# Cross-scan layers: part of an image's finish moved to its second turn, small blocks folded, y copied by block

## What was changed

In both cross layers, z, SiLU and shift of an image go to the end of the image's own second turn, and the tables of tile numbers of all side steps are rewritten. The skip products of both orders become one, done in the second turn. The 64-row second block of the finish (y_b, gate_b, sq_b) is laid out as 128 x 512, so that its centring is one round and not two. y is copied block by block, each block as its last fold is done, and each block's first fold of the next image waits for its own block only. At a turn's end the next turn's first B row is loaded ahead of its first C row. Weights and set-up follow the new layout (two more small loads).

```diff
-FINISH = {("z", 0): (0, 1), ("z", 1): (2, 3), ("shift", 0): (12, 13), ("cent", 0): (14, 16), ("cent", 1): (18, 20),
-          ("var", 0): (23, 25), ("out", 0): (27, 29)}
-PREPARE = [{("u", 0): (5, 6), ("u", 1): (8, 9), ("bc", 0): (10, 11), ("dt", 0): (22, 24), ("dt", 1): (30, 31),
-            ("dt", 2): (32, 33), ("sum", 0): (34, 35), ("u", 2): (36, 37), ("sum", 1): (39, 40), ("sum", 2): (42, 43)},
-           {("u", 0): (4, 5), ("u", 1): (7, 8), ("bc", 0): (10, 11), ("dt", 0): (14, 16), ("dt", 1): (18, 20),
-            ("dt", 2): (22, 24), ("u", 2): (26, 27), ("sum", 0): (28, 29), ("sum", 1): (31, 32), ("sum", 2): (36, 37)}]
-ACT_SOFTPLUS = [{("exp", 0): 28, ("log", 0): 29, ("one", 0): 30, ("less", 0): 31, ("relu", 0): 33, ("exp", 1): 36,
-                 ("log", 1): 37, ("one", 1): 38, ("less", 1): 39, ("exp", 2): 39, ("log", 2): 40, ("relu", 1): 41,
-                 ("one", 2): 41, ("less", 2): 42, ("relu", 2): 44},
-                {("exp", 0): 21, ("log", 0): 22, ("one", 0): 23, ("less", 0): 24, ("relu", 0): 26, ("exp", 1): 27,
-                 ("log", 1): 28, ("one", 1): 29, ("less", 1): 30, ("relu", 1): 32, ("exp", 2): 33, ("log", 2): 34,
-                 ("one", 2): 35, ("less", 2): 36, ("relu", 2): 38}]
-POOL_GAP = [{29: 0, 36: 1, 39: 2}, {22: 0, 28: 1, 34: 2}]
+FINISH = [{("cent", 0): (1, 3), ("cent", 1): (4,), ("var", 0): (10, 11), ("out", 0): (15, 16)},
+          {("z", 0): (36, 37), ("z", 1): (38, 39), ("shift", 0): (43, 44)}]
+PREPARE = [{("u", 0): (6, 7), ("u", 1): (8, 9), ("bc", 0): (12, 13), ("dt", 0): (17, 18), ("dt", 1): (20, 21),
+            ("dt", 2): (23, 24), ("u", 2): (25, 26), ("sum", 0): (28, 30), ("sum", 1): (33, 35), ("sum", 2): (38, 40)},
+           {("u", 0): (3, 4), ("u", 1): (5, 6), ("bc", 0): (8, 9), ("dt", 0): (11, 12), ("dt", 1): (14, 15),
+            ("dt", 2): (17, 18), ("u", 2): (19, 20), ("sum", 0): (22, 24), ("sum", 1): (27, 29), ("sum", 2): (32, 34)}]
+ACT_SOFTPLUS = [{("exp", 0): 23, ("log", 0): 24, ("one", 0): 25, ("less", 0): 26, ("relu", 0): 28, ("exp", 1): 29,
+                 ("log", 1): 30, ("one", 1): 31, ("less", 1): 32, ("relu", 1): 34, ("exp", 2): 35, ("log", 2): 36,
+                 ("one", 2): 37, ("less", 2): 38, ("relu", 2): 40},
+                {("exp", 0): 17, ("log", 0): 18, ("one", 0): 19, ("less", 0): 20, ("relu", 0): 23, ("exp", 1): 24,
+                 ("log", 1): 25, ("one", 1): 26, ("less", 1): 27, ("relu", 1): 29, ("exp", 2): 30, ("log", 2): 31,
+                 ("one", 2): 32, ("less", 2): 33, ("relu", 2): 35}]
+POOL_GAP = [{24: 0, 30: 1, 36: 2}, {18: 0, 25: 1, 31: 2}]
 ACT_SIDES = ("u", "bc", "dt", "sum", "z", "cent", "var")
-SILU_AT, RSTD_AT, Y_AT, ADD_AT = 10, 29, 3, 33
+SILU_AT, RSTD_AT, Y_AT, ADD_AT = 43, 16, 1, 21
 SKIP_AT = (1, 2, 3)
+CROSS_SKIP_AT = (0, 1, 2)
...
                 for g in range(GROUPS):
                     if g + 1 < GROUPS:
-                        load_b(number * GROUPS + g + 1, turn.r, g + 1)
-                        load_c(number, number * GROUPS + g + 1, turn.r, g + 1)
+                        load_b(number, number * GROUPS + g + 1, turn.r, g + 1)
+                        load_c(number * GROUPS + g + 1, turn.r, g + 1)
                     else:
-                        load_c(turn.next, turn.next * GROUPS, turn.next_order, 0)
-                        load_b(turn.next * GROUPS, turn.next_order, 0)
+                        load_b(turn.next, turn.next * GROUPS, turn.next_order, 0)
+                        load_c(turn.next * GROUPS, turn.next_order, 0)
...
                 elif kind == "shift":
                     pe.wait_ge(silued, 2 * turn.done_image + 2)
-                    rows, parts = C, [(w_ob_a[:, :], gate_a[:, s]), (w_ob_b[:, :], gate_b[0:BLK, s])]
+                    rows, parts = C, [(w_ob_a[:, :], gate_a[:, s]), (w_ob_b[quarter(i), :], gate_b[quarter(i), 0:HALF])]
                 elif kind == "cent":
-                    pe.wait_ge(y_out, 6 * turn.done_image + 6)
+                    pe.wait_ge(y_out, 5 * turn.done_image + 5)
                     if j == 0:
-                        parts = [(cent_w[:, :], y_a[:, s]), (less_w[0:BLK, :], y_b[0:BLK, s])]
+                        parts = [(cent_w[:, :], y_a[:, s]), (less_w[quarter(i), :], y_b[quarter(i), 0:HALF])]
                     else:
-                        rows, parts = BLK, [(less_w[:, 0:BLK], y_a[:, s]), (cent_w[0:BLK, 0:BLK], y_b[0:BLK, s])]
+                        folded = True
+                        parts = [[(less_w[:, 0:BLK], y_a[:, t]) for _, t in halves()],
+                                 [(cent_w[quarter(h), quarter(h)], y_b[quarter(h), 0:HALF]) for h in range(2)]]
                 elif kind == "var":
-                    wait_side(pe, turn.use(("cent", 1), 1))
-                    parts = [(mean_w[:, :], sq_a[:, s]), (mean_w[0:BLK, :], sq_b[0:BLK, s])]
+                    wait_side(pe, turn.use(("cent", 1), 0))
+                    parts = [(mean_w[:, :], sq_a[:, s]), (mean_w[quarter(i), :], sq_b[quarter(i), 0:HALF])]
                 else:
-                    rows, parts = C, [(w_o_a[:, :], gate_a[:, s]), (w_o_b[:, :], gate_b[0:BLK, s])]
+                    rows, parts = C, [(w_o_a[:, :], gate_a[:, s]), (w_o_b[quarter(i), :], gate_b[quarter(i), 0:HALF])]
                 pe.wait_ge(side_free, n + 1)
-                for k, (lhs, rhs) in enumerate(parts):
-                    m = nc.tensor.matmul(side_ps[0:rows, :], lhs, rhs, start=(k == 0), stop=(k == len(parts) - 1))
+                for k, part in enumerate(parts):
+                    flags = {"start": k == 0, "stop": k == len(parts) - 1}
+                    if folded:
+                        for h, (lhs, rhs) in enumerate(part):
+                            m = nc.tensor.matmul(side_ps[quarter(h), :], lhs, rhs, skip_group_check=True, **flags)
+                    else:
+                        m = nc.tensor.matmul(side_ps[0:rows, :], part[0], part[1], **flags)
                 m.then_inc(side_ready, 1)
...
-                    if t == 0 and o == 0:
-                        pe.wait_ge(y_free, turn.b + 1)
+                    if t < NBLK and o == 0 and turn.finish:
+                        pe.wait_ge(y_out, 5 * turn.done_image + (2, 4, 5)[c])
                     pe.wait_ge(multiplied, number * NT + t + 1 + MULT0)
                     first, last = o == 0 and t < NBLK, o == 1 and t >= NT - NBLK
                     for i in range(2):
                         m = nc.tensor.matmul(y_ps[i * BLK:(i + 1) * BLK, c, :], fold[:, :], y_half(t, o, i),
                                              start=first, stop=last, skip_group_check=True)
                     m.then_inc(y_added, 1)
-                    if t in SKIP_AT:
-                        k = SKIP_AT.index(t)
+                    if o == 1 and t in CROSS_SKIP_AT:
+                        k = CROSS_SKIP_AT.index(t)
                         rows, j = ((0, 0), (BLK, 0), (0, 1))[k]
                         for i in range(2):
                             nc.tensor.matmul(y_ps[i * BLK:(i + 1) * BLK, k, :],
-                                             skip_diag[rows:rows + BLK, o, j, rows:rows + BLK],
+                                             skip_diag[rows:rows + BLK, j, rows:rows + BLK],
                                              y_half(u[rows:rows + BLK, j, :], o, i), start=False, stop=False,
...
-                    ins = nc.scalar.copy(gate_a[:, s] if j == 0 else gate_b[0:BLK, s], side_ps[0:(128, BLK)[j], :])
+                    if j == 0:
+                        ins = nc.scalar.copy(gate_a[:, s], side_ps[:, :])
+                    else:
+                        ins = nc.scalar.copy(gate_b[quarter(i), 0:HALF], side_ps[0:BLK, :])
                 elif kind == "cent":
                     if j == 1 and i == 0:
                         act.wait_ge(x_added, turn.done_image + 1)
-                    act.wait_ge(gated, 4 * turn.done_image + 2 * j + i + 1)
-                    to, r = ((sq_a, 128), (sq_b, BLK))[j]
-                    ins = nc.scalar.activation(to[0:r, s], side_ps[0:r, :], ACT.Square)
+                    act.wait_ge(gated, 3 * turn.done_image + 2 * j + i + 1)
+                    ins = nc.scalar.activation((sq_a, sq_b)[j][:, s], side_ps[:, :], ACT.Square)
...
-                nc.scalar.activation(gate_b[0:BLK, :], gate_b[0:BLK, :], ACT.Silu).then_inc(silued, 1)
+                nc.scalar.activation(gate_b[:, 0:HALF], gate_b[:, 0:HALF], ACT.Silu).then_inc(silued, 1)
...
-                act.wait_ge(y_added, (image + 1) * 2 * NT + SUM0)
-                for i, s in halves():
-                    for c, to in enumerate((y_a[0:BLK, s], y_a[BLK:128, s], y_b[0:BLK, s])):
-                        nc.scalar.copy(to, y_ps[i * BLK:(i + 1) * BLK, c, :]).then_inc(y_out, 1)
-                act.wait_ge(y_out, 6 * (image + 1))
-                act.sem_inc(y_free, 1)
+                for c in range(NBLK):
+                    act.wait_ge(y_added, (image + 1) * 2 * NT - NBLK + c + 1 + SUM0)
+                    if c == 2:
```

(88 more changed lines are left out.)

## The program it belongs to

```python
xz = jnp.einsum('bhwc,ec->bhwe', x, in_proj_weight)
xin, z = jnp.split(xz, 2, axis=-1)
...
xs = jnp.concatenate([x_hwwh, jnp.flip(x_hwwh, axis=-1)], axis=1)
x_dbl = jnp.einsum('bkdl,kcd->bkcl', xs, x_proj_weight)
...
dts = jnp.einsum('bkrl,kdr->bkdl', dts, dt_projs_weight)
As = -jnp.exp(A_logs)
out_y = _selective_scan(xs.reshape(Bb, -1, L), dts.reshape(Bb, -1, L), As, Bs, Cs, Ds, dt_projs_bias.reshape(-1)).reshape(Bb, K, D_INNER, L)
...
y = out_y[:, 0] + inv_y[:, 0] + wh_y + invwh_y
...
y4 = (y4 - mu) / jnp.sqrt(var + EPS)
y4 = out_norm_weight[None, :, None, None] * y4 + out_norm_bias[None, :, None, None]
y = jnp.transpose(y4, (0, 2, 3, 1))
y = y * jax.nn.silu(z)
return jnp.einsum('bhwd,cd->bhwc', y, out_proj_weight)
```

## The kernel as it stood

| what | value |
| --- | --- |
| median of three timed runs | 3706.26 us |
| profiled execution, its own time | 3695.08 us |
| its span | 3693.3 us |
| mean granted TensorE clock | 0.804 |
| PE / DVE / ACT / POOL busy | 75% / 81% / 55% / 77% |
| POOL, product with the C row (L865), 768 times | 1799.3 us, mean 2362 ns |
| POOL, injection (L852), 256 times | 605.2 us, mean 2364 ns |
| DVE, the three scans of a group (L973), 256 times each | 585.2, 581.1 and 585.3 us |

### Profiler output for the unedited kernel

How to read it: one execution, slowest core, us unless ns; L and a number is a source line. 1 busy time by engine, 2 the same in 40 slices (tenths; PEclk the granted TensorE clock), 3 DMA queues, 4 the chain that set the end, 5 groups by cost and what they waited for, 6 DMA issues and landing times. The chain is left out here.

```text
span 3693.3 us, 27850 instructions
## 1 busy us (share of the span) xinstructions
PE 2781.2 (75%) x6084; PEld 633.8 (17%) x6084; DVE 2993.3 (81%) x1944; ACT 2038.8 (55%) x2278; POOL 2825.9 (77%) x1212
## 2 busy tenths in 40 slices
PE   5768777887888788335767676688778787887887
PEld 2111111111111112111111122111111111111111
DVE  1889898988998896675988923999889888988893
ACT  3566565656565665314565525656565656656562
POOL 1889989998998897003665614999889989998993
PEclk9787887878887878657888778788787878878788
DMA  2655646563755554103443405475546555564652
GB/s 54 158 132 140 150 119 155 136 153 85 177 131 137 128 141 107 29 0 87 121 115 82 102 0 117 122 165 136 135 115 150 140 129 125 142 157 111 156 135 59
DMA packets 140402, 437.16 MB, mean 118 GB/s; under 512 B 33429, under 2 KB 34139, under 8 KB 139915
## 3 DMA queue, kind: packets, MB, share of 16 engines
q1 hardware_dynamic: 140234, 435.53, 49.0%
HBM read 307.50 MB, written 6.82 MB: 85 GB/s over the span
## 5 line engine op out<-in xcount | busy, mean ns | idle before, releaser
L865 POOL TENSOR_TENSOR L_read<-L_state,L_c_rows 128x1024 f32<-128x1024 f32 x768 | 1799.3, 2362 | 120.0 <-DVE L_state L973 78.7
L656 PE MATMUL L_y_ps<-L_read,L_fold 128*64 128x512 f32 x3072 | 1241.8, 908 | 340.8 <-POOL L_read L865 310.8
L796 ACT ACTIVATE L_work_ps<-L_delta,L_a_neg 128x1024 f32<-128x1024 f32 x256 | 286.3, 1118 | 647.7 <-DVE L_state L973 647.6
L852 POOL TENSOR_TENSOR L_state<-L_du,L_b_rows 128x1024 f32<-128x1024 f32 x256 | 605.2, 2364 | 25.3 <-POOL L_read L865 3.2
L973 DVE TENSOR_TENSOR_SCAN L_state<-L_decay,L_work_ps 128x1024 f32<-128x1024 f32 x256 | 585.2, 2286 | 26.7 <-DVE L_work_ps L954 1.9
L973 DVE TENSOR_TENSOR_SCAN L_state<-L_work_ps,L_state 128x1024 f32<-128x1024 f32 x256 | 581.1, 2270 | 18.2 <-POOL L_state L852 15.7
L796 ACT ACTIVATE L_decay<-L_delta,L_a_neg 128x1024 f32<-128x1024 f32 x512 | 584.5, 1142 | 16.7 <-issue 6.9
L973 DVE TENSOR_TENSOR_SCAN L_state<-L_decay,L_row_ps 128x1024 f32<-128x1024 f32 x256 | 585.3, 2287 | 8.8
L954 DVE TENSOR_TENSOR L_work_ps<-L_du,L_row_ps 128x1024 f32<-128x1024 f32 x256 | 314.3, 1228 | 269.6 <-issue 142.9
L656 PEld LDWEIGHTS L_y_ps<-L_read,L_fold 128*64 128x64 f32 x3072 | 189.2, 159 | 1264.8 <-POOL L_read L865 832.8
L1503 POOL TENSOR_TENSOR L_read<-L_state,L_c_rows 128x1024 f32<-128x1024 f32 x96 | 236.7, 2466 | 167.4 <-DVE L_state L1609 142.8
(11 more groups left out here) (322 smaller groups left out, 2971.7 us busy)
## 6 DMA issues: line engine op xcount, KB each, us to landing
L_c_rows<-L_bc_dram SPq DMA_DIRECT2D x580, 256.0 KB, 4.0
L_b_rows<-L_bc_dram SPq DMA_DIRECT2D x580, 256.0 KB, 4.2
L_delta<-L_delta SPq DMA_DIRECT2D x204, 256.0 KB, 5.9
L_du<-L_du SPq DMA_DIRECT2D x140, 256.0 KB, 6.1
L_du<-L_u SPq DMA_DIRECT2D x64, 256.0 KB, 6.0
L_bc_dram<-L_dbl SPq DMA_DIRECT2D x40, 128.0 KB, 3.4
L_delta<-L_delta_a SPq DMA_DIRECT2D x16, 256.0 KB, 4.3
L_du<-L_du_a SPq DMA_DIRECT2D x16, 256.0 KB, 5.1
```

The costliest lines, as they stand in the source:

```text
L656: m = nc.tensor.matmul(y_ps[i * BLK:(i + 1) * BLK, c, :], fold[:, :], y_half(t, o, i), start=first, stop=last, skip_group_check=True)
L796: nc.scalar.activation(to[:, :], delta2[:, d * NBLK + c, :], ACT.Exp, scale=a_neg[:, o * 2 + d, c, p:p + 1]).then_inc(decay_ready, 1)
L852: nc.gpsimd.tensor_tensor(state[:, last, :], du2[:, d * NBLK + last, :], b_rows[:, g % 2, :], ALU.mult).then_inc(injected_c, 1)
L865: nc.gpsimd.tensor_tensor(read[:, t % READS, :], state[:, t % STATES, :], c_rows[:, g % 2, :], ALU.mult).then_inc(multiplied, 1)
```

## Measured

Change in run time: -3.1%.

The changed kernel takes 3590.5 us (median of four runs, 3587.4 to 3597.0), the kernel before 3705.5 us in the same comparison: ratio 0.9691, 95% interval 0.9675 to 0.9708, or 115 us less. The profiled execution of before was among its fastest (span 3693.3 us), that of after the slowest of its four (3595.1 us), so the two traces differ by 98.2 us only.

A forecast was written before the change was run, and what follows sets the result against it. GpSimd was taken to pace the turns, with VectorE close behind, and a serial chain through one PSUM bank to set each layer's end. 3706 minus 47 (tails) minus 44 (turns, net) gave 3615 us, range 3580 to 3650.

The forecast's parts named there:

- 47 us were forecast for two layers: Behind the last fold: centring starts 20.0 us earlier and the folded block drops a 3.6 us round, 23.6 us per layer.
- 44 us net were forecast: Inside the turns: GpSimd's waits partly go, about 56 us for eight images, less about 12 us taken back.
- 56 us gained: Inside the turns: GpSimd's waits for TensorE, the softplus row and some for VectorE go, about 7 us per image, eight images.
- 12 given back by the crowded second turn: z and shift rounds crowd the second turn and, once more per layer, the last image, taking back about 12 us.
- the waits for VectorE: GpSimd's waits for VectorE inside the turns, 33.3 us in three images: some of it expected back.
- the earlier B row: At a turn's start: worth nearly nothing, as GpSimd is the later one there.
- The waits for TensorE at the start and for the softplus row: GpSimd's waits in three images: the 16.1 us for TensorE and most of the 9.8 us for the softplus row go.
- The price of the move: Crowded second turns take back about 12 us; slower case: 9 us in each of eight, 72 us, chance of slower 0.03.

## Afterwards

### Why the prediction was right in the sum and wrong in its parts

The time came out at 3590.5 us, inside the stated 3580 to 3650 us and 24.5 us under the forecast of 3615 us. The main cause of the gain is not the move of z, SiLU and shift. With the four small parts alone (the small block folded so that its centring is one round, y copied by block, one skip product, B row first) and all steps at their old places, the kernel took 3629.8 us, 78 of the 115 us. The fold alone, on the kernel before, took it to 3656.0 us, 50 us. Moving z, SiLU and shift on top of the small parts, with the second turn's other steps spaced anew for it, gave 3620.2 us, which their intervals don't tell from 3629.8; spacing the first turn's steps anew gave the rest, to 3590.5 us.

A turn is one scan order of one image, an image's first or second; the tail is the serial work behind a layer's last scan. Lengths of turns and tails are those of one profiled execution of each kernel, and those of before and after differ by 98.2 us, not 115; so some 17 of the 24.5 us do not stand in these lengths.

- In the tails, 47 us were forecast for two layers, and 37.0 us came (tails of 49.1 and 49.4 us became 30.8 and 30.7). The mechanism held: the first centring product starts 0.73 us behind the last fold instead of 20.7. The size did not. The term took the rounds at the durations that they had before, when the clock was at its upper level behind the z rounds and their filler products. Without these the granted clock in the first layer's tail was 0.57 and then 0.50, the lower of the two levels (1.2 GHz), until about 1442 us: three centring rounds took 5.77, 5.85 and 4.66 us (16.3 us from 1429.58 to 1445.86) against 3.69, 3.71 and 3.61 before (11.0 us), 5.3 us per layer. In the last layer they also took 16.3 us. That is the whole miss. The kernel with the small parts alone, which still has z and the filler products there, took 11.1 us for the three rounds; with the move and the second turn's new spacing added they took 16.3 us.
- The Trainium skill, TensorE: Matmul & The Clock Gate, in its Part 1 on the clock gate, says that "the default state is throttled, and activity releases the throttle". The trace of this tail agrees: TensorE was busy for 4.42 of 5 us at 0.57 and for 8.00 of 8 us at 0.50, the next stretch was at 0.92, and a pair of products that took 1.97 us in the first stretch took 1.10 us in the last.
- Inside the turns 44 us net were forecast: 56 us gained, 12 given back by the crowded second turn. Measured in the two traces are 103.7 us gained in the first turns (1420.3 to 1316.6 us) and 41.3 us lost in the second (1290.8 to 1332.1), 62.4 net. Both terms were too small by more than 40 us and nearly 30 us. These errors, and the 10 us missing in the tails, partly cancelled, so it is in part luck that the sum lies in the range. The term also used less than its own items give: 16.1 us and most of 9.8 us over three images are about 8 us per image before any of the waits for VectorE, and 7 were taken; those for VectorE, of which some was expected, stayed (33.3 and 33.1 us).
- The gain was too small in good part because the fold was counted in the tail only. With the fold alone the turns gave 26.8 us and the tails 11.6 us. GpSimd, the pacing engine, then waited 9.8 us less for TensorE (40.2 to 30.4 us in the launch), 8.6 us less for ScalarE's softplus steps on one of its buffers (39.5 to 30.9) and 4.3 us less for VectorE's scans (78.7 to 74.4). So a round saved in a turn counts although TensorE is busy for 75% of the launch. That it does so because the round's steps stand ahead of folds, softplus steps and scans in each engine's order is the likely reason; which step counts was not taken apart. The new spacing of the first turn's steps is the other large part: it shortened the first turns by 38.5 us and lengthened the second by 14.6.
- The prediction put the earlier B row at nearly nothing, because GpSimd would be the later engine at a turn's start. This is not borne out. With the B row put behind the C row again, the kernel with the small parts went from 3629.8 to 3641.6 us, all its turns together were 19.9 us longer, and ScalarE stood 3.87 us for the row; in the trace of before it had stood 3.92 us at that place. The two intervals touch, so the size is not settled.
- The waits for TensorE at the start and for the softplus row were rightly named as going: in three images the first fell from 16.1 to 5.8 us, the second from 9.8 us to none. The late copy of y seems the smaller part of the first. Put back alone on the kernel with the small parts, it cost 7.8 us by the medians, with intervals that overlap, and left GpSimd's waits for TensorE at 14.4 us, where they had been 15.6; both skip products put back cost 13.2 us, clear of that kernel, and raised these waits to 25.7 us.
- The price of the move was named but sized too low, and its place was another. With the first turn's spacing as before, the move and the second turn's new spacing together gave 10.7 us in the first turns with a finish and cost 32.1 us in the second. About 17 us of this stood at tiles 30 to 35 of 48, around the last softplus sum, and only 7 us net at tiles 36 to 47, where z, SiLU and shift went and which that sum left. One such stand in the changed kernel: VectorE stood 4.33 us at a late softplus sum. The scan behind it, whose GpSimd input was done at 1376.2 us, started at 1381.98, and GpSimd waited 3.55 us for it.

Left open: why the second turns grew by another 14.6 us when only the first turn's steps were spaced anew, which of the fold's savings works in the turns, and what the move would cost without the second turn's new spacing.

### What to carry to other kernels

A side step on an engine that also feeds the bottleneck can be paid for by the bottleneck, even where that engine is not full: here the folded block, with one round less per image, was worth 50 us, 27 of them in the turns. Cut whole rounds first, then move them. A step that is moved between stages is a trade, to be priced at both ends, and with it the steps that are spaced anew to make room; here 32 us at one end ate the 32 us gained at the other ends. When work that kept TensorE busy is taken from ahead of a serial tail, price the tail's products at the lower clock; here that was 5.3 us per tail. Whether filler products left ahead of the tail would have kept these 5.3 us was not tried.

### What the runs showed of the hardware that was not expected

At the start of the second turns the granted TensorE clock is low although TensorE is busy: 0.50 to 0.60 in the first 25 us of all eight after, 0.51 to 0.57 before. After, second turn of the first image, two stretches of 25 us, with the columns length, busy us and counts of PE, PEld, DVE, ACT, POOL, granted clock, DMA share, GB/s:

```profile
267.00:292.00 25.00, 22.15 (x42) 4.05 (x42) 24.62 (x14) 11.92 (x12) 24.17 (x11) 0.50 0.72 172
292.00:317.00 25.00, 25.00 (x53) 4.50 (x52) 22.21 (x14) 15.29 (x19) 23.06 (x11) 0.98 0.72 164
```

The rows show 0.50 with 22.15 of 25 us busy, then 0.98 with all of it busy. In the first layer's tail after, the clock stood at 0.50 in the stretch from 1434 to 1442 us, with TensorE busy throughout, and rose behind that. Busy time at the lower clock is partly the clock's own doing, as products last nearly twice as long there (1.97 against 1.10 us a pair in that tail), so it does not say that an engine had more to do.
